# Identity products in TensorE's gaps at both ends of an attention and feed-forward kernel, and a later place for GpSimd's last sums

### What does this kernel compute?

```python
x = x + _L0_attn_ref(_layernorm(x, axis=-1), Wq, Wk, Wv, Wr)     # dense causal attention
x = x + _L0_ffn_ref(_layernorm(x, axis=-1), Wqkv, ...)           # six layers:
...
for i in range(DEPTH):
    x = attn_layer(shift_tokens(x), Wqkv[i], q_scale[i], k_scale[i], Wo[i]) + x
    x = ffn_layer(shift_tokens(x), ln_g[i], ln_b[i], W1[i], b1[i], W2[i], b2[i]) + x
...
def ffn_layer(x, g, bln, W1, b1, W2, b2):
    mu = x.mean(-1, keepdims=True)
    var = ((x - mu) ** 2).mean(-1, keepdims=True)
    xn = (x - mu) / jnp.sqrt(var + 1e-05) * g + bln
    hg = xn @ W1 + b1
    a, gate = jnp.split(hg, 2, -1)
    return a * jax.nn.gelu(gate, approximate=False) @ W2 + b2
```

### What does the change do?

TensorE's program gets a helper that multiplies the 128 x 128 identity by itself into two banks of PSUM. It is called with 11 products ahead of the first turn, after a wait for the identity, and with 16 products between the down products of the step before the last and the last turn. GpSimd waits for VectorE's last scaling ahead of its three last sums.

```diff
+        def pe_keep_clock(n):
+            for i in range(n):
+                pe.matmul(bank[i % 2][:, 0:P], ident[:, :], ident[:, :], start=True, stop=True)
...
             def pe_dense_program():
+                pe.wait_ge(s_c, 6)
+                pe_keep_clock(11)
                 pe_ln_turn(0)
...
                 for part in range(2):
                     pe_ffn_down(LAST - 1, part)
+                pe_keep_clock(16)
                 pe_ffn_turn(LAST)
                 for i in range(6):
                     pe_ffn_up(LAST, i)
...
                 pool_last_norm()
+                pool.wait_ge(l_last_scaled.sem, l_last_scaled.at(0))
                 pool_ffn_b2(LAST - 1)
                 pool_last_rest()
```

### What does the profiler show before the change?

The page is one execution under the profiler, slowest core; times in us unless marked ns, Lnnn a source line. Parts: engine busy times, 40 slices in busy tenths (PEclk is TensorE's granted clock), DMA queues, the critical chain, the costliest instruction groups (busy, mean ns, idle before and its releaser), DMA issues.

```text
span 2057.5 us, 59937 instructions
## 1 busy us (share of the span) xinstructions
PE 2002.3 (97%) x22992; PEld 1240.0 (60%) x22992; DVE 1495.6 (73%) x3296; ACT 1425.4 (69%) x2704; POOL 1454.1 (71%) x1436
## 2 busy tenths in 40 slices
PE   8999999999699999999999999999999999999997
PEld 4555555555365666666666666666666666666653
DVE  5666676666687787777787777777777877777863
ACT  5666566665367777777777777677777777777773
POOL 3344443433697888878978888878888888888761
PEclk9999999999899999999999999999999999999999
DMA  4000000000355554445544464544644546454451
GB/s 137 6 1 11 1 7 6 6 1 4 105 139 136 140 156 121 109 126 153 151 112 124 127 163 129 131 117 116 178 123 112 137 127 162 114 133 119 122 127 35
DMA packets 219130, 206.96 MB, mean 101 GB/s; under 512 B 32482, under 2 KB 211680, under 8 KB 218720
## 3 DMA queue, kind: packets, MB, share of 16 engines
q1 hardware_dynamic: 218848, 203.14, 37.7%
HBM read 84.58 MB, written 14.68 MB: 48 GB/s over the span
## 4 chain that ended last, share of the span: by engine, by line
PE 66%; ACT 5%; issue 3%; DVE 1%; POOL 0%; DMA 0%; SPq 0%; ACTq 0%; DVEq 0%; POOLq 0%
PE bank L932 17%; PE bank L1044 15%; PE bank L1145 9%; PE bank L1073 6%; PE bank L1282 5%; PE bank L1120 5%; PE bank L966 3%; PE bank L1304 3%; ACT L979 1%; PE bank L1165 1%; ACT U L1051 1%; ACT GE L1288 1%; PE bank L1256 1%; PE bank L901 1%; ACT LG L979 0%
## 5 line engine op out<-in xcount | busy, mean ns | idle before, releaser
L1044 PE MATMUL bank<-WU,XT 128*32 128x512 f32 x3072 | 414.4, 599 | 4.7 <-ACT U L1051 1.4
L932 PE MATMUL bank<-XT,WQK 128*128 128x256 f32 x1520 | 390.4, 390 | 15.4 <-DVE T L953 9.3
L677 POOL TENSOR_SCALAR PR<-PR,RI 128x512 f32<-128x512 f32 x256 | 174.0, 694 | 294.2 <-DVE RI L564 293.0
L958 POOL TENSOR_TENSOR T<-T 128x512 f32<-128x512 f32 x288 | 362.6, 1283 | 23.2 <-DVE T L953 23.2
L1010 POOL TENSOR_TENSOR T<-T,RB 128x512 f32<-128x512 f32 x288 | 361.5, 1294 | 1.3 <-DMA RB<-norms 1.3
L1110 POOL TENSOR_TENSOR PL<-PL,RIL 128x512 f32<-128x512 f32 x192 | 199.3, 1050 | 222.0 <-DVE RIL L1103 222.0
L932 PEld LDWEIGHTS bank<-XT,WQK 128*128 128x128 f32 x1520 | 269.0, 192 | 106.6 <-issue 42.2
L483 ACT ACTIVATE PR<-PR,NM 128x512 f32<-128x512 f32 x256 | 183.6, 718 | 165.9 <-DVE NM L559 164.8
L1051 ACT ACTIVATE U<-bank 128x512 f32<-128x512 f32 x384 | 227.0, 591 | 74.9 <-PE bank L1044 74.2
L938 ACT ACTIVATE SQ<-bank 128x512 f32<-128x512 f32 x380 | 225.9, 594 | 66.2 <-PE bank L932 66.2
L953 DVE TENSOR_TENSOR T<-bank,TAB 128x512 f32<-128x512 f32 x380 | 258.8, 681 | 0.0
(11 more groups left out here) (146 smaller groups left out, 3411.4 us busy)
## 6 DMA issues: line engine op xcount, KB each, us to landing
RB<-norms SPq DMA_DIRECT2D x384, 128.0 KB, 3.1
QP<-T SPq DMA_DIRECT2D x192, 256.0 KB, 4.8
KZ<-T1F SPq DMA_DIRECT2D x192, 128.0 KB, 3.0
KZ<-T SPq DMA_DIRECT2D x192, 128.0 KB, 2.8
TAB<-rotary_dram SPq DMA_DIRECT2D x24, 512.0 KB, 6.1
norms<-RN SPq DMA_DIRECT2D x95, 128.0 KB, 1.7
WQK<-wqk_halves_dram SPq DMA_DIRECT2D x12, 512.0 KB, 5.6
WVS<-wv_turned_dram SPq DMA_DIRECT2D x29, 128.0 KB, 2.6
```

Source lines behind the costliest of these rows:

```text
L932: m = pe.matmul(b[:, ab * HALF:(ab + 1) * HALF], WQK[n % 3][:, i, ab, :], XT[s % 2][:, hf * HALF:(hf + 1) * HALF], start=True, stop=True)
L958: pool.tensor_tensor(t1, t1, T2[i % 2][:, ::-1, :], ALU.add).then_inc(l_rotated.sem, 1)
L1044: i = pe.matmul(bank[1][h * WIN:(h + 1) * WIN, :], XT[s % 2][:, c0:c0 + WIN], WU[:, lp * HG + h, :], start=True, stop=True)
```

### How fast was the old version?

| | before |
|---|---|
| median of 3 runs | 2058.82 us (2058.48 to 2060.66) |
| profiled execution, own time | 2059.34 us |
| profiled execution, span | 2057.5 us |
| mean granted clock | 0.993 |
| TensorE matmul busy | 2002.3 us, 97% of the span |
| VectorE busy | 1495.6 us, 73% |
| ScalarE busy | 1425.4 us, 69% |
| GpSimd busy | 1454.1 us, 71% |

### What happened to the run time?

New time over old: 0.9959, so close to no change.

| | before | after |
|---|---|---|
| median | 2059.02 us (6 runs, 2058.48 to 2061.23) | 2050.9 us (6 runs, 2048.83 to 2052.69) |
| profiled execution, own time | 2059.34 us | 2052.69 us |
| profiled execution, span | 2057.5 us | 2050.9 us |
| first scores begin (profile) | 13.80 us | 11.54 us |
| from the begin of the 24 down products of the step before the last to the end of the span | 25.47 us | 20.20 us |

The ratio after to before is 0.9959, 95% interval 0.9949 to 0.997: about 8.4 us less, 6.2 to 10.5. The profiled execution of the changed kernel is the longest of its six. The six runs of before are the three that stand ahead and three more on the same chip.

A forecast was written before the change was run, and what follows sets the result against it. The prediction took the program's end as a chain of single steps, not a full engine. Scalings 3.0, clock at the end 2.3 and begin 1.5 sum to 6.8 us, giving 2052.0 us, in 2049.9 to 2055.2; chance of faster 0.82.

The forecast's parts named there:

- The scalings: End of program: VectorE's four scalings without GpSimd's sums beside them, 4.09 us against 1.12 us, take 3.0 us off the path.
- That GpSimd's sums can wait: End: behind VectorE's last scaling, GpSimd's 3.8 us of sums end near 2043; the last addition needs them eight microseconds later.
- the first saving: End: the 3.0 us from VectorE's four scalings no longer running beside GpSimd's three sums.
- The clock at the end: End: sixteen identity products fill TensorE's gap to about 2038.9; turn and up products at full clock save 2.3 us.
- the second term: End: TensorE's clock stays full, so 4.6 us of turn and up products at half pace become 2.3 us.
- The begin: Begin: eleven products from 2.75 us bring the clock's rise forward; four 512-column passes before the first scores save 1.5 us.
- That the begin's gain reaches the end: Whole kernel: TensorE is 97% busy afterwards, so the begin's 1.5 us should reach the end.
- The way to the other side: Both ends: identity products at half clock delay the first turn 0.6 us and overrun the end, 2060.1 us; slower, chance 0.03.

### Why was the prediction right?

**The cause.** The kernel is faster, 2050.9 us beside 2059.02, because two stretches at its ends, which nothing overlaps, became shorter: the last 25.47 us, from the down products of the step before the last, became 20.20 us, and the way to the first attention scores 11.54 us and not 13.80. At the end, VectorE's scalings lost 2.98 us when GpSimd's sums no longer ran beside them, and TensorE's clock, kept full, gave 2.30 us more. The end is two thirds of the gain. With GpSimd's wait and the sixteen identity products at the end alone, the last stretch took 20.24 us and the kernel ran at 0.9969 of the time before (0.9957 to 0.9981); with the eleven products at the begin alone it ran at 0.9982 (0.9974 to 0.9991).

**The scalings.** The prediction took 3.0 us for VectorE's four scalings no longer running beside GpSimd's three sums, 4.09 us against the 1.12 us of the same work at the begin. They took 1.11 us, 2.98 us less, and 1.11 us too with GpSimd's wait alone. The Trainium skill (SBUF — State Buffer, section "Who interferes with whom") says that VectorE and GpSimd share a pair of SBUF ports, that a `tensor_scalar` can take it in a two-port mode, and that whoever issues second then blocks for the other's whole instruction. The durations agree: one scaling takes 0.34 us alone and up to 1.42 us beside GpSimd, whose sums kept their 1.26 us. The port itself shows in no trace here.

**That GpSimd's sums can wait.** Behind the last scaling they were to take 3.8 us, end near 2043 and delay nobody, with eight microseconds to spare. They delayed nobody: they ended at 2042.94, and the addition that needs their result began at 2047.49, 4.55 us later. The eight microseconds counted only the first saving. That the end fits is luck: the sums began at 2037.80 and not 2039.1 and took 5.1 us, 2.25 us for the first one beside two additions of VectorE. One of VectorE's additions took 1.67 us and not 0.69; neither was on the path.

**The clock at the end.** The prediction took 2.3 us for the turn (TensorE's transposes of the scaled tokens) and the up products behind it at full and not at half clock, if the identity products fill TensorE's gap to 2038.9. Thirty-two instructions took 3.74 us, TensorE idled 0.56 us ahead of the turn, the granted clock stayed at full. The turn became 0.46 us shorter; from the first up product to the down products it is 5.24 us and not 7.08, 1.84 us less. Together 2.30 us.

**What the sum did not say.** The two terms stood in the prediction as separate amounts, 3.0 and 2.3 us. They pay in full only together: with GpSimd's wait alone the end became 1.80 us shorter, since the turn came earlier into a clock that stayed at half for another 8.0 us (up products 8.38 us); with the products alone it became 0.78 us shorter, since 3.53 us of idle time were left and the clock fell just ahead of the up products (6.87 us). Both gave 5.23 us. These are single profiles, and the same end of the program, left as it was, took 25.47 us in one and 26.02 us in another. The sum came out right because the products were to end at 2038.9, just ahead of the turn's new begin at 2039.1: the second term presupposed the first.

**The begin.** Here a term was mis-sized: 1.5 us was put down for four 512-column passes of TensorE, though the rows it goes by (2.07 against 1.12 us for two) give 1.9 us, and 2.26 us was saved up to the first scores. The turn's own gain, 0.47 us, was left out, and the passes gave 1.79 us. The eleven products ended at 7.36 us, 0.17 us ahead of the turn's begin at 7.53, so they delayed nothing.

**That the begin's gain reaches the end.** The prediction expected all of it there, because TensorE is busy for 97% of the time. A gain arrives: the products at the begin alone made the kernel faster by 1.9 to 5.4 us. But in the profiled execution only 1.33 us of 2.26 were left ahead of the last stretch. The loss is a fall of the clock near 491 us, 1.06 us, and about even changes after it; the prediction had no term for the clock in the middle. The kernel with GpSimd's wait alone, which has none of the added products, had that fall too (granted clock 0.73 over four microseconds).

**The way to the other side.** Identity products at half clock, overrunning their gaps, would have given 2060.1 us. (At the begin, 5.5 us from 2.75 on end at 8.25 and not at 8.1, so the delay is 0.7 us and not 0.6.) At the end the clock was full from their first to their last. At the begin the condition was largely met: they took 4.58 us, where half clock was put at 5.5 us and 22 instructions at the 0.117 us each of the end would take 2.57, and they ended with 0.17 us to spare.

**The size.** The two stretches give 7.53 us; the ratio of after to before, 0.9959 (0.9949 to 0.997), allows 6.2 to 10.5 us; the forecast was 6.8 us, short by the 0.76 us of the begin. That the two profiled spans differ by 6.6 us, close to it, is chance: the begin gave 0.76 us more and the middle took 0.93.

### What carries over to other kernels?

Look at the two ends of a long kernel by themselves: TensorE busy for 97% of the span says nothing of a chain of single steps, where half clock and a second engine that slows the critical one cost their whole length. Cheap products in a gap pay little when they stop short of the next real work, so shorten the gap first and fill the rest: apart the two measures gave 1.80 and 0.78 us, together 5.23 us. When work of GpSimd can stand anywhere in a stretch, put it where VectorE's critical instructions are over.

### What was unexpected of the hardware?

The clock's fall and rise do not keep a fixed distance from the work. It fell 2.6 us after TensorE's last instruction in the kernel before, 1.9 us after it with the wait alone, 3.7 us with the products at the begin alone, and outlived 3.53 us of idle time with the products at the end alone. With the products at the end alone it fell 0.4 us after the turn's end, 4.6 us after the last product. It rose 5.7, 8.0 and 6.8 us after the turn's begin in the first three. (Each moment is worked out from the mean clock of a window: 0.94 over the 2.9 us from 2035.0 puts the fall at 2037.55 if the clock went from full to half in one step.)

The runs of the kernel before also differ with the clock: of its 28 runs on the second chip, the twelve with a mean granted clock of 0.993 took 2058.3 to 2061.4 us, the ten with 0.991 or less 2061.0 to 2065.6.

The column of the granted clock reads 1.00 from 0 to 13 us in the kernel before, while two 512-column passes take 2.07 us there and 1.12 us later. At the begin the durations tell the clock, not the column.
